# Flamingo-style cross attention: key maxima in seven pieces around the score groups

### What does this kernel compute?

```python
qh = (x @ wq.T + bq).reshape(Bx, N, H, d).transpose(0, 2, 1, 3)
kh = (memory @ wk.T + bk).reshape(Bx, -1, H, d).transpose(0, 2, 1, 3)
vh = (memory @ wv.T + bv).reshape(Bx, -1, H, d).transpose(0, 2, 1, 3)
a = jax.nn.softmax(jnp.einsum('bhnd,bhmd->bhnm', qh, kh) / jnp.sqrt(jnp.float32(d)), axis=-1)
ca = jnp.einsum('bhnm,bhmd->bhnd', a, vh).transpose(0, 2, 1, 3).reshape(Bx, N, Cx)
...
x = x + jnp.tanh(g_xattn[0]) * _L0_xattn_ref(_layernorm(x, axis=-1), ctx_1024, ...)
x = x + jnp.tanh(g_ffn[0]) * _L0_ffn_ref(_layernorm(x, axis=-1), ...)
```

### What was edited?

The scores of the maxima of a sequence are cut into seven pieces in place of six. For strips 0 and 1 they are 330, 330, 330 and 510 keys, for strips 2 and 3 three of 500. A piece of 330 stands ahead of each score group, a piece of 500 (strips 2 and 3) right behind it; the piece of 510 stands between the weighted sums of group 0 and the last value tiles. Weighted sums and value tiles are no longer cut by maxima. The middle keys of a later sequence are computed in bank 6 in place of 7, the last ones in 7 in place of 6, so the middle ones now wait for all reductions. The first piece explicitly waits for the copied shift. ScalarE copies the first keys after the exponential of group 2, not ahead of it, and two other small steps of ScalarE and VectorE move. Unwritten slots of `part_max` hold a very low number. The first sequence keeps six pieces of 500.

```diff
 
             return v[:, b, :] if is_int(b) else v[:, bass.ds(b, 1), :].rearrange("p o w -> p (o w)")
 
-        K_BANKS, V_BANKS, SHIFT_BANK = (7, 7, 6), (7, 7, 7), 5
-        M_BANKS = (5, 6) * 6
-        MAXES = STRIPS * GROUPS
-        PAIRS = MAXES // 2
+        V_BANKS, SHIFT_BANK, MAX_BANK = (7, 7, 7), 5, 5
+
+        def key_banks(b):
+
+            return (7, 7, 6) if b < 2 else (7, 6, 7)
+
+
+        def max_pieces(b):
+
+            if b == 0:
+                return [(st, r, r * KW, (r + 1) * KW) for r in range(GROUPS) for st in (0, 2)]
+            return [(0, 0, 0, 330), (2, 0, 0, 500), (0, 1, 330, 660), (2, 1, 500, 1000),
+                    (0, 3, 990, 1500), (0, 2, 660, 990), (2, 2, 1000, 1500)]
+
+        def pieces_until(b):
+
+            return 0 if b == 0 else len(max_pieces(0)) + (b - 1) * len(max_pieces(1))
 
 
         @block.sync
...
                     if part == 2:
                         second_norm(c)
                     value_copy(b + 1, 1 - par, 2, 3)
-                if b < B - 2:
-                    key_copy(b + 2, par, 0, 1)
                 probabilities(b, 2, par)
                 if b < B - 2:
-                    key_copy(b + 2, par, 1, GROUPS)
+                    key_copy(b + 2, par)
 
             for b in range(B):
                 sequence(b, b % 2)
...
 
             def maximum(b, j):
 
-                dve.wait_ge(max_mm, b * MAXES + (2 * j + 2))
-                r, st = divmod(2 * j, STRIPS)
-                V.tensor_reduce(out=part_max[0:PAIR, st:st + 2, r], in_=psum[0:PAIR, 5:7, 0:KW], axis=AX.X, op=ALU.max).then_inc(max_read, 1)
+                st, slot, k0, k1 = max_pieces(b)[j]
+                dve.wait_ge(max_mm, 2 * (pieces_until(b) + j + 1))
+                V.tensor_reduce(out=part_max[0:PAIR, st:st + 2, slot], in_=psum[0:PAIR, MAX_BANK:MAX_BANK + 2, 0:k1 - k0],
+                                axis=AX.X, op=ALU.max).then_inc(max_read, 1)
 
             def shift(b, par):
 
-                dve.wait_ge(max_read, b * PAIRS + PAIRS)
+                dve.wait_ge(max_read, pieces_until(b + 1))
                 V.tensor_reduce(out=neg_max[0:PAIR, :], in_=part_max[0:PAIR, :, :], axis=AX.X, op=ALU.max, negate=True).then_inc(neg_found, 1)
                 dve.wait_ge(neg_found, b + 1)
                 V.tensor_scalar(neg16[0:PAIR, :], neg_max[0:PAIR, :], 1.0 / MS, None, mul).then_inc(neg_ready, 1)
...
                 if i1 == GT:
                     last.then_inc(v_mm, 1)
 
-            def maximum(b, par, k):
-
-                r, st = divmod(k, STRIPS)
-                rows = slice(st * SR, (st + 1) * SR)
-                if k == 0:
+            def maxima(b, par, j):
+
+                st, slot, k0, k1 = max_pieces(b)[j]
+                if j:
+                    pe.wait_ge(max_read, pieces_until(b) + j)
+                else:
                     pe.wait_ge(q16_done, b + 1)
-                if st == 0:
-                    pe.wait_ge(k16_done, b * GROUPS + (r + 1))
-                mm(bank[M_BANKS[k]][0:PAIR, 0:KW], q16[par][rows, :], k16[par][rows, r * KW:(r + 1) * KW]).then_inc(max_mm, 1)
+                pe.wait_ge(k16_done, b * GROUPS + (k1 + KW - 1) // KW)
+                for i in range(2):
+                    rows = slice((st + i) * SR, (st + i + 1) * SR)
+                    mm(bank[MAX_BANK + i][0:PAIR, 0:k1 - k0], q16[par][rows, :], k16[par][rows, k0:k1]).then_inc(max_mm, 1)
 
             def spread_shift(b):
 
...
             def sequence(b, par):
                 more, keys = not is_int(b, B - 1), not (is_int(b) and b >= B - 2)
 
-                def maxima(k):
-
-                    if k == 0:
-                        pe.wait_ge(k_done, b * GROUPS + 2 * GROUPS)
-                    else:
-                        pe.wait_ge(max_read, (b + 1) * PAIRS + k // 2)
-                    maximum(b + 1, 1 - par, k)
-                    maximum(b + 1, 1 - par, k + 1)
-
+                def next_maxima(j):
+
+                    if j == 0:
+                        pe.wait_ge(k_done, (b + 1) * GROUPS + (2 if b else GROUPS))
+                    maxima(b + 1, 1 - par, j)
+
+                c, part = asked(b)
+                if more and b:
+                    pe.wait_ge(shift_ready, b + 1)
+                    next_maxima(0)
                 scores(b, par, 0)
                 if more:
-                    maxima(0)
-                if not is_int(b, 0):
+                    next_maxima(1 if b else 0)
+                if b:
                     weighted(b - 1, 1 - par, 2, 1 - par)
                 if more:
+                    pe.wait_ge(k_done, (b + 2) * GROUPS)
                     value_tiles(b + 1, 1 - par, 0, 0, 2)
-                    maxima(2)
-                    c, part = asked(b)
+                    if not b:
+                        next_maxima(1)
+                    value_tiles(b + 1, 1 - par, 0, 2, 4)
                     if part == 0:
                         pe.wait_ge(o_copied, b)
                         project(c, ASK_BANK)
...
                     if part == 3:
                         pe.wait_ge(o_copied, b)
                         asked_features(c, ASK_BANK)
-                    value_tiles(b + 1, 1 - par, 0, 2, 4)
+                    next_maxima(2)
                 else:
                     dense_rows(0, 0)
 
                 scores(b, par, 1)
                 if more:
-                    maxima(4)
+                    next_maxima(3)
                     pe.wait_ge(v_done, b * GROUPS + (GROUPS + 1))
                     value_tiles(b + 1, 1 - par, 1)
-                    c, part = asked(b)
                     if part == 0:
                         pe.wait_ge(ca_added, c + 1)
                     if part == 1:
                         pe.wait_ge(ca_copied, c + 1)
                     if part == 3:
                         pe.wait_ge(x2_tr_evac, c + 1)
-                weighted(b, par, 0, par, 0, 2)
-                if more:
-                    maxima(6)
-                weighted(b, par, 0, par, 2, 4)
+                weighted(b, par, 0, par)
                 if not more:
                     dense_rows(0, 1)
                 if more:
+                    next_maxima(4)
                     pe.wait_ge(v_done, b * GROUPS + (GROUPS + 2))
                     value_tiles(b + 1, 1 - par, 2)
-                    maxima(8)
+                    next_maxima(5)
 
                 scores(b, par, 2)
+                if more:
+                    next_maxima(6)
                 if keys:
                     pe.wait_ge(v_done, b * GROUPS + 2 * GROUPS)
                     key_rows(b + 2, par, 0)
-                if more:
-                    maxima(10)
                 weighted(b, par, 1, 1 - par)
                 if not more:
                     dense_rows(0, 2)
                 if keys:
-                    pe.wait_ge(k_done, b * GROUPS + (2 * GROUPS + 1))
+                    pe.wait_ge(max_read, pieces_until(b + 2))
                     key_rows(b + 2, par, 1)
                 if more:
                     spread_shift(b + 1)
                 if keys:
+                    pe.wait_ge(k_done, b * GROUPS + (2 * GROUPS + 1))
                     key_rows(b + 2, par, 2)
 
             for b in range(B):
```

More of the change, by code:

```diff
@@ L125, in flamingo_block @@
         q32 = [sb(f"q32_{i}", [P, PAIR]) for i in range(2)]
-        part_max = sb("part_max", [P, STRIPS, GROUPS])
+        part_max = sb("part_max", [P, STRIPS, GROUPS + 1])
         neg_max = sb("neg_max", [P, STRIPS])
@@ L665, in key_copy @@
                     act.wait_ge(k_mm, b * GROUPS + (r + 1))
-                    nc.scalar.activation(k32[par][:, r * KW:(r + 1) * KW], bank[K_BANKS[r]][:, 0:KW], ACT.Copy, scale=1.0 / WS).then_inc(k_done, 1)
+                    nc.scalar.activation(k32[par][:, r * KW:(r + 1) * KW], bank[key_banks(b)[r]][:, 0:KW], ACT.Copy, scale=1.0 / WS).then_inc(k_done, 1)
             def value_copy(b, par, g0=0, g1=GROUPS):
@@ L766, in sequence @@
                     copy_sums(b - 1)
+                if b < B - 1:
+                    value_copy(b + 1, 1 - par, 0, 1)
                 if part == 1:
@@ L770, in sequence @@
                     second_gained(c, ASK_BANK)
-                if b < B - 1:
-                    value_copy(b + 1, 1 - par, 0, 1)
                 probabilities(b, 1, 1 - par)
@@ L924, in input_statistics @@
                 variances(LN_IN, c, lambda t, i: x_tm[0:TP, t, :])
+            step(V.memset(part_max[:], -3.0e38))
             input_statistics(0)
@@ L1063, in sequence @@
                 c, part = asked(b)
-                for j in range(PAIRS):
+                for j in range(len(max_pieces(1))):
                     if more:
                         maximum(b + 1, j)
-                    if j == 1:
+                    if b and j == 1:
+                        gather_sums(b - 1)
+                    if j == 2:
                         if part == 0:
@@ L1071, in sequence @@
                             tile_statistics(c)
```

(17 more changed lines are left out.)

### Where does the old version spend its time?

The page is one execution under the profiler, slowest core; times in us unless marked ns, Lnnn a source line. Parts: engine busy times, 40 slices in busy tenths (PEclk is TensorE's granted clock), DMA queues, the critical chain, the costliest instruction groups (busy, mean ns, idle before and its releaser), DMA issues.

```text
span 890.9 us, 36778 instructions
## 1 busy us (share of the span) xinstructions
PE 851.5 (96%) x16188; PEld 629.7 (71%) x16188; DVE 642.0 (72%) x1383; ACT 590.3 (66%) x984; POOL 584.1 (66%) x878
## 2 busy tenths in 40 slices
PE   4899999999999999999999789979999999999997
PEld 3566776777777677777676457858787878788876
DVE  6656666666666666666665578878988988898775
ACT  3656666566665676656665568757677767777775
POOL 7656665665756757657577567898887888786100
PEclk9999999999999999999999999989999999999999
DMA  8112112112122121121102000010101010000000
GB/s 302 35 38 72 45 66 72 48 63 71 40 73 72 39 73 40 71 73 38 38 4 97 1 1 2 2 37 19 43 2 49 6 44 3 1 1 1 13 11 22
DMA packets 10359, 38.44 MB, mean 43 GB/s; under 512 B 1112, under 2 KB 4824, under 8 KB 9184
## 3 DMA queue, kind: packets, MB, share of 16 engines
q1 hardware_dynamic: 9776, 35.39, 11.9%
q10 hardware_dynamic: 432, 0.81, 0.3%
HBM read 35.28 MB, written 0.92 MB: 41 GB/s over the span
## 4 chain that ended last, share of the span: by engine, by line
PE 77%; DVE 12%; POOL 6%; ACT 2%; issue 2%; DMA 1%; SPq 0%; POOLq 0%; DVEq 0%; ACTq 0%
PE psum L1291 65%; PE psum L1398 7%; DVE part_max L951 4%; PE psum L1375 3%; DVE q_region L1192 2%; DMA t<-in_ctx_t 1%; POOL z_grp L554 1%; DVE y_tm L1212 1%; DVE neg L958 1%; PE psum L1646 1%; DVE neg_max L956 1%; POOL w_raw L477 1%; ACT z_tm L653 1%; POOL ln_shift L403 1%; POOL e_scale L547 0%
## 5 line engine op out<-in xcount | busy, mean ns | idle before, releaser
L951 DVE TENSOR_REDUCE part_max<-psum 112x2 f32<-112x1000 f32 x192 | 230.4, 1200 | 132.2 <-PE psum L1291 132.2
L854 ACT ACTIVATE q_region<-psum,b_fold 128x448 f32<-128x448 f32 x256 | 157.5, 640 | 70.3 <-PE psum L1291 61.5
L1192 DVE TENSOR_TENSOR q_region<-q_region 128x448 f16<-128x448 f32 x256 | 167.9, 693 | 45.6 <-ACT q_region L849 44.3
L422 POOL TENSOR_TENSOR q_region<-q_region,ones 128x500 f16<-128x500 f32 x96 | 97.9, 1021 | 145.2 <-ACT q_region L666 145.2
L733 ACT ACTIVATE q_region<-psum 125x1792 f32<-125x1792 f32 x96 | 159.7, 1663 | 46.9 <-PE psum L1291 46.9
L1291 PE MATMUL psum<-q_region 128*112 128x128 f16 (+2 forms) x1920 | 168.4, 246 | 0.0
L1291 PEld LDWEIGHTS psum<-q_region 128*112 128x112 f16 (+1 forms) x1920 | 128.3, 124 | 31.4 <-issue 0.8
L849 ACT CAST q_region<-q_region 128x448 f16<-128x448 f32 x256 | 139.3, 575 | 0.0
L1291 PEld LDWEIGHTS psum<-q,q_region 32*125 32x125 f32 x3072 | 105.3, 184 | 0.2
L1291 PE MATMUL psum<-q,q_region 32*125 32x112 f32 x3072 | 104.6, 268 | 0.0
L1398 PE MATMUL psum<-q_region 125*32 125x56 f32 x6144 | 102.4, 215 | 0.0
(11 more groups left out here) (185 smaller groups left out, 1626.5 us busy)
## 6 DMA issues: line engine op xcount, KB each, us to landing
t<-in_ctx_t SPq DMA_DIRECT2D x32, 750.0 KB, 4.3
w_raw<-in_w SPq DMA_DIRECT2D x8, 1024.0 KB, 5.2
x_tm<-in_x SPq DMA_DIRECT2D x4, 224.0 KB, 6.6
out<-x_tm SPq DMA_DIRECT2D x4, 224.0 KB, 2.5
squares_s<-in_squares ACTq DMA_DIRECT2D x1, 576.0 KB, 5.0
dense_s<-in_dense SPq DMA_DIRECT2D x1, 512.0 KB, 10.9
rows_s<-in_rows ACTq DMA_DIRECT2D x1, 201.0 KB, 7.0
b_raw<-in_b SPq DMA_DIRECT2D x8, 2.0 KB
```

The costliest lines, as they stand in the source:

```text
L422: T(k16[par][:, keys], k32[par][:, keys], ones32[:, 0:1].to_broadcast([P, KW]), mul).then_inc(k16_done, 1)
L854: nc.scalar.activation(h32[par][:, q, :], bank[q][:, 0:CW], ACT.Gelu, scale=1.0 / WS, bias=b1_fold[l % 2][:, k:k + 1]).then_inc(gelu_done, 1)
L951: V.tensor_reduce(out=part_max[0:PAIR, st:st + 2, r], in_=psum[0:PAIR, 5:7, 0:KW], axis=AX.X, op=ALU.max).then_inc(max_read, 1)
L1192: V.tensor_tensor(h_lo[par][:, q, :], h32[par][:, q, :], h_hi[par][:, q, :], sub).then_inc(hlo_done, 1)
```

### How long did it take before?

| what | value |
|---|---|
| time, median of 3 runs | 892.69 us (891.02 to 896.7) |
| the profiled execution: time, span | 892.69 us, 890.9 us |
| busy: PE, DVE, ACT, POOL | 96%, 72%, 66%, 66% |
| PE busy from 100 to 400 us (attention) | 298.57 of 300 us, granted clock 1.00 (its upper level, 2.4 GHz) |
| one sequence, from a group 0 to the next (307.34 to 320.71 us) | 13.37 us |
| weighted sums of one group, whole (308.74 to 309.67 us) | 0.93 us |
| the same, cut in two with a pair of maxima between (299.80 to 301.30 us) | 1.50 us |
| last matmul of the middle keys to the spread of the shift (306.00 to 306.44 us; those matmuls follow each other by 0.21 us) | 0.44 us |
| value tiles of one group, whole (312.40 to 313.23 us) | 0.83 us |
| the same, cut in two with a pair of maxima between (309.67 to 310.99 us) | 1.32 us |

### What did the forecast say?

TensorE, almost never idle in the attention, was the bound: pieces in a row plus waits. A sequence saves 0.05 us but waits a new 0.15; thirty at 0.1 us more give 3 us: 895 us, range 882 to 906.

### Faster or slower?

Slower: a run takes 1.6% more time than it did.

The changed kernel takes 906.36 us (median of 4 runs, 904.25 to 908.86) against 891.86 us for the kernel before on the same chip: ratio 1.016, 95% interval 1.0125 to 1.0195, so it is slower. The profiled span grows from 890.9 to 903.9 us, by 13.0. From the first score group to the last it is 443.08 us after (48.44 to 491.52) and 429.96 before (48.36 to 478.32): 13.1 us, so the whole loss lies in the attention. A plain sequence (one into which no part of the later layers is worked) takes 13.78 us there, where it took 13.37.

What follows compares the result with a forecast made beforehand.

Steps and rivals of the forecast that it cites:

- sum for one sequence: Attention on TensorE: savings and added costs came to 0.05 us less, against a new wait of about 0.15 us.
- A piece behind a score group cannot overlap it, since the reduction of the piece ahead ends only with the group: Score groups: reduction frees the banks after 1.2 to 1.3 us, so nothing overlaps; the three take about 1.6 us.
- The 510-key piece is followed by too little work before the next: End of weighted sums: only 0.8 us of value tiles follow, next piece comes 1.74 us after; together 0.37 us more.
- Uncut value tiles give back 0.49 us: Value tiles: no longer cut by a pair of maxima, they save 0.49 us a sequence together with that pair.
- The wait for the shift gives back 0.2 us: TensorE's wait for the shift: it goes, saving about 0.2 us a sequence.
- The first piece waits 0.15 us for the copies of keys and queries: Start of next sequence: keys copied after the 1.66 us exponential, then GpSimd needs 1.02 and 0.28; wait about 0.15 us.
- Thirty sequences at 0.1 us: Whole attention: each of thirty sequences costs 0.1 us more, giving 3 us in all.
- The way to a faster kernel (strips overlap, copies come in time, 873 us): Score groups: piece behind starts 0.2 us earlier in each, 0.65 us a sequence, 873 us; faster by over 1% had 0.18.

### Why was the prediction wrong?

The main cause of the loss: the maxima have one pair of PSUM banks (the memory that matmuls write to), every piece of the maxima must wait until VectorE has reduced the one ahead of it, and the new order puts four of the seven pieces closer to their forerunner than a reduction takes. With the reduction of the 510-key piece shortened to 51 keys, so that the next piece found the banks free, a sequence fell from 13.78 to 13.20 us (before the change: 13.37) and the kernel to 0.9947 of the time before; with all three kinds of wait shortened (behind the 330-key pieces, behind the 510-key piece, and ahead of the first piece for GpSimd's copy of the queries), to 12.68 us and 0.9817. The changed kernel itself is at 1.016.

The prediction was 895 us, range 882 to 906, no change the likeliest; measured are 906.36 against 891.86 us. The step that failed is its sum for one sequence: the mechanism was right, but the terms added up to 0.1 us more for a plain sequence, and 0.41 was measured. Point by point, for one sequence:

- **A piece behind a score group cannot overlap it, since the reduction of the piece ahead ends only with the group.** Right in the mechanism, sized too low. The reduction of 660 elements ended at 319.22 us and the piece behind started at 319.28. Piece, scores and piece together were put at 1.6 us and took 1.63, 1.67 and 1.66; the rises forecast for the three groups (0.2, 0.2, and 0.13 less where a pair of maxima went) came out at 0.23, 0.26 and 0.08 less, 0.14 us more in all. The banks came free after 1.27 us (321.38 to 322.65), inside the 1.2 to 1.3 estimated, but the next piece started only 0.05 us later and cost 0.35 us, not 0.30. With the reductions of the 330-key pieces cut to 33 keys, the three took 1.43 us in groups 1 and 2, so the overlap was there to be had.
- **The 510-key piece is followed by too little work before the next.** Right, and in size by some luck: weighted sums, piece and value tiles went from 2.30 us (313.23 to 315.53) to 2.69 (323.89 to 326.58), 0.39 more against the 0.37 forecast. The 1.50 us for the cut weighted sums came from a sequence whose pair had waited for a reduction (its end at 300.37, the pair at 300.42); a plain one takes 1.44 (313.23 to 314.67). The value tiles were put at 0.80 us and took 0.86 before (314.67 to 315.53). The two errors cancel. Moving the piece back between two halves of the weighted sums won 0.30 us a sequence.
- **Uncut value tiles give back 0.49 us.** Right: 1.32 to 0.83 us.
- **The wait for the shift gives back 0.2 us.** Mis-sized. The 0.44 us ahead of the spread of the shift had been held against 0.21, the step between two equal matmuls; a matmul of another shape comes 0.30 us later even with nothing to wait for (330.34 to 330.64 after the change). It gave back 0.14.
- **The first piece waits 0.15 us for the copies of keys and queries.** The right wait, mis-sized: 0.23 us. With the queries copied first it was gone, and a sequence fell by 0.20 us.
- **Thirty sequences at 0.1 us.** This is the failed step, which put the time outside the range. The true term is 0.41 us; of the 0.3 missing, 0.14 are the score groups, 0.14 the end of the sequence (0.06 the shift, 0.08 the copies), 0.02 the 510-key piece. Each was small, but all fell on one side, and thirty times 0.3 is 9 us. The first two sequences were not looked at: they lost 0.95 and 0.97 us, about 0.55 each more than a plain one. In the first, a piece of 500 keys is followed by two value tiles only, and the next piece waits 0.84 us for its reduction.
- **The way to a faster kernel (strips overlap, copies come in time, 873 us).** It was named as a way and not taken, which the measurement bears out: it needs banks that are free, and only the run with all three waits shortened came near it, 876.53 us.

The account of the attention: the first two sequences 1.9 us, the next 28 on the mean 0.44 us (plain ones 0.41, those with a share of the output projection up to 0.6), 12.4 in all, one idle of 0.95 told below, less 2.2 us for the last two sequences: 13.1 us. About 1.6 of these 2.2 us are TensorE's clock in the last sequence, whose score groups took 7.71 us from the first to the last before (470.61 to 478.32) and 6.14 after. In the kernel before, TensorE stood idle for 1.28 and 0.43 us ahead of and behind the last spread of a shift, and from 473 to 475 us its granted clock was 0.50 (the lower level, 1.2 GHz): 64 weighted matmuls took 1.40 us there (471.81 to 473.21). After the change the idle times were 0.81 and 0.43 us, the clock stayed at 1.00, and the same 64 took 0.93 us (486.57 to 487.50). Whether other executions differ in the same way is not shown.

### What carries over to other kernels?

Before moving producers of a buffer that has no second copy, lay the turn-round time beside the work that will stand between two of them: here 0.41 us from a 330-key piece to its reduction and 0.85 for the reduction, 1.7 us in all for the largest piece. Here the overlap of the strips won nothing while that time was longer. And when a forecast per round is multiplied by thirty, a tenth of a microsecond in each of three terms makes 9 us, so the step between two instructions has to be read from a pair of the same two shapes.

### What did the runs show that was not expected?

A wait can be invisible in the idle column: of the four pieces of a sequence that start 0.05 or 0.06 us after a reduction, three show no idle time, since the modelled ends of the matmuls ahead reach past their starts. Comparing the end of one engine's row with the start of the other's shows it.

One idle of 0.95 us stands in the middle of a run of 64 weighted matmuls of the changed kernel, although the program makes them wait only ahead of the first; it shows as "issue":

```profile
304.18 0.97 PE L1413 MATMUL psum<-q_region 125*32 125x56 f32 x59
306.10 0.30 PE L1413 MATMUL psum<-q_region 125*32 125x56 f32 x5 [0.95 <-issue]
```

The four kernels with a single edit show the same, 0.80 to 0.93 us long and ending between 295 and 304 us; the one with all three waits shortened shows 1.15 us, ending at 288.35. The kernel before has no idle above 0.32 us between 52 and 469 us. In each of the six kernels an 8 KB transfer of instructions (queue q14) starts within 0.13 us of the start of this idle, at 305.12 us in the changed kernel; but the kernel before has such a transfer at 295.79 us, and the changed kernel one at 224.76, with no idle beside them, and two of the six show further idles of about 0.7 us in such matmuls without one. So a link is not shown. What stops TensorE there was not tried and stays open.
